# A fused decoder layer: broadcast matmuls of B over 128 rows, and a new instruction order on every engine

**Profiler page.** The page is one execution under the profiler, slowest core; times in us unless marked ns, Lnnn a source line. Parts: engine busy times, 40 slices in busy tenths (PEclk is TensorE's granted clock), DMA queues, the critical chain, the costliest instruction groups (busy, mean ns, idle before and its releaser), DMA issues.

```text
span 1871.1 us, 32124 instructions
## 1 busy us (share of the span) xinstructions
PE 1713.2 (92%) x11432; PEld 1213.9 (65%) x11432; DVE 1492.1 (80%) x2279; ACT 1550.3 (83%) x2339; POOL 1331.6 (71%) x743
## 2 busy tenths in 40 slices
PE   6457789999999999999999999999999999998997
PEld 2124456677766767677666767677676767777886
DVE  4888888888878898888878888788889898885321
ACT  4456588999979899898989999898989898987652
POOL 0998787787877878687878878688787877795000
PEclk8566799999999999999999999999999999999999
DMA  3111111111101211111111211121121211120000
GB/s 157 40 57 52 56 52 57 47 57 43 61 25 51 63 52 62 43 58 41 36 57 53 63 47 57 36 63 33 49 63 52 63 47 47 39 63 1 7 6 7
DMA packets 47194, 91.88 MB, mean 49 GB/s; under 512 B 5424, under 2 KB 5424, under 8 KB 46768
## 3 DMA queue, kind: packets, MB, share of 16 engines
q1 hardware_dynamic: 47024, 89.66, 15.2%
HBM read 84.92 MB, written 4.72 MB: 48 GB/s over the span
## 4 chain that ended last, share of the span: by engine, by line
PE 55%; ACT 24%; issue 9%; DVE 7%; POOL 4%; ACTq 0%; DVEq 0%; POOLq 0%
PE y_ps L399 18%; PE a_ps L546 6%; ACT hid L853 5%; ACT decay L844 5%; PE b_ps L577 4%; PE a_ps L450 3%; ACT L853 3%; PE h_ps L389 3%; ACT L844 3%; PE f_ps L389 2%; POOL state L1518 2%; PE a_ps L435 2%; DVE state L1328 2%; PE h_ps L391 2%; PE h_ps L390 2%
## 5 line engine op out<-in xcount | busy, mean ns | idle before, releaser
L1518 POOL TENSOR_TENSOR state<-state,c_all 128x1024 f32<-128x1024 f32 x256 | 624.1, 2443 | 268.2 <-DVE state L1328 242.6
L1328 DVE TENSOR_TENSOR_SCAN state<-decay,in_ps 128x1024 f32<-128x1024 f32 x256 | 584.6, 2284 | 58.0 <-ACT decay L844 30.9
L1527 POOL TENSOR_TENSOR ysum<-ysum,state 128x1024 f32<-128x1024 f32 x256 | 607.3, 2372 | 12.2
L399 PEld LDWEIGHTS y_ps<-w2s,hid 128*128 128x128 f32 x4096 | 497.2, 192 | 80.3 <-issue 65.8
L399 PE MATMUL y_ps<-w2s,hid 128*128 128x128 f32 x4096 | 527.3, 278 | 11.2 <-DVE acc L1304 11.2
L844 ACT ACTIVATE decay<-dt,par 128x504 f32<-128x504 f32 x512 | 338.0, 705 | 21.5 <-DVE state L1328 20.3
L1321 DVE TENSOR_TENSOR in_ps<-b_ps,du 128x1024 f32<-128x1024 f32 x256 | 313.1, 1223 | 35.9 <-PE b_ps L577 33.6
L853 ACT ACTIVATE hid<-h_ps,par 128x512 f32<-128x512 f32 x256 | 176.7, 690 | 75.7 <-PE h_ps L391 70.4
L1304 DVE SCALAR_TENSOR_TENSOR acc<-y_ps,par,acc 128x128 f32<-128x128 f32 x448 | 125.4, 342 | 100.6 <-PE y_ps L399 100.6
L853 ACT ACTIVATE hid<-f_ps,par 128x512 f32<-128x512 f32 x256 | 176.0, 688 | 23.5 <-PE f_ps L391 21.0
L577 PE MATMUL b_ps<-bc,select_r 48*128 48x512 f32 x256 | 134.4, 525 | 57.1 <-DVE in_ps L1321 56.9
(11 more groups left out here) (129 smaller groups left out, 2696.2 us busy)
## 6 DMA issues: line engine op xcount, KB each, us to landing
c_all<-c_rows SPq DMA_DIRECT2D x256, 256.0 KB, 3.4
xt<-x_t SPq DMA_DIRECT2D x16, 256.0 KB, 3.3
ctxs<-ctx_t SPq DMA_DIRECT2D x16, 256.0 KB, 3.6
xtok<-x_tok SPq DMA_DIRECT2D x16, 256.0 KB, 4.2
out<-acc SPq DMA_DIRECT2D x16, 256.0 KB, 4.8
hid<-w SPq DMA_DIRECT2D x1, 2048.0 KB, 9.7
w2s<-w SPq DMA_DIRECT2D x1, 2048.0 KB, 14.1
par<-params SPq DMA_DIRECT2D x1, 1005.5 KB, 4.9
```

The source lines that it names most:

```text
L399: mm = pe.matmul(y_ps[:, t * P:(t + 1) * P], hid[:, u % HID_RING, t * P:(t + 1) * P], w2s[:, u * D:(u + 1) * D], start=j == 0, stop=j == H ...
L1328: dve.tensor_tensor_scan(state_of(S, n).rearrange("p h t -> p (h t)"), decay[:, n % DECAY_RING].rearrange("p h t -> p (h t)"), in_ps[:].re ...
L1518: pool.tensor_tensor(h, h, c_all[:, n % C_RING, :].unsqueeze(1).to_broadcast([P, HALVES, TOK]), ALU.mult).then_inc(prod_done, 1)
L1527: pool.tensor_tensor(ysum[:, q], ysum[:, q], state_of(S, n), ALU.add).then_inc(add_done, 1)
```

**Timings so far.**

- time, median of 3 runs: 1868.38 us (1867.84 to 1872.5)
- profiled execution, its own time: 1872.92 us
- its span in the trace: 1871.1 us
- granted TensorE clock, mean: 0.955
- busy: TensorE (matmul): 1713.2 us (92%)
- busy: TensorE weight load: 1213.9 us (65%)
- busy: ScalarE: 1550.3 us (83%)
- busy: VectorE: 1492.1 us (80%)
- busy: GpSimd: 1331.6 us (71%)
- chain that ended last: PE 55%, ACT 24%, issue 9%, DVE 7%, POOL 4%

**Reference program.**

```python
# state-space block: 256 inner channels, 16 states
xz = einsum('bld,ed->ble', x, W_in); x_in, z = split(xz)
xc = silu(causal_conv4(x_in) + conv_b)
dt_lo, Bm, Cm = split(einsum('ble,fe->blf', xc, W_xp), [8, 24])
dt = softplus(dt_lo @ W_dt.T + b_dt)
h = exp(dt[..., None] * A) * h + dt[..., None] * Bm[:, :, None, :] * xc[..., None]  # over l
y = (h * C).sum(-1) + xc * D
x = layernorm(x + (y * silu(z)) @ W_out.T)
# cross attention on ctx: 16 heads of 8
x = layernorm(x + softmax(q k / sqrt(8)) v @ wo.T + bo)
# 8 experts of 512 hidden units, top 2
h = gelu(einsum('td,ehd->eth', x, fc1_w) + fc1_b)
x = layernorm(x + einsum('te,eto->to', combine, h @ fc2_w + fc2_b))
```

**Change tried.**

`select_r` and `bc` grow from 48 to 128 partitions; the rows above 48 are zero (of `select_r` from the parameters, of `bc` copied once from the zeroed `decay`), and each broadcast matmul takes all 128. `split_b`, which writes 48 rows of `bc`, stays. The lists of all five engines are permuted within the iteration, with the order of the attention's banks (`q1` before `comb`; in A_FILLED also `x0` before `pv3`). The diff is cut to its core; the lists below show the places spoken of later, and the other hunks move single calls in the same way.

```diff
-A_ORDER = [..., "sc10", "sc11", "comb", "q1",
+A_ORDER = [..., "sc10", "sc11", "q1", "comb",
...
-        select_r = sb("select_r", [48, NSTATE], F32R)
+        select_r = sb("select_r", [P, NSTATE], F32R)
-        bc = sb("bc", [48, 2, TOK], F32R)
+        bc = sb("bc", [P, 2, TOK], F32R)
...
-                pe.matmul(b_ps[:], select_r[:, n:n + 1].to_broadcast([48, P]), bc[0:48, q, :],
+                pe.matmul(b_ps[:], select_r[:, n:n + 1].to_broadcast([P, P]), bc[:, q, :],
                           start=True, stop=True).then_inc(b_ready, 1)
...
-            dve.tensor_copy(select_r[:], pc("select", 0, NSTATE, rows=48)).then_inc(setup["dve"], 1)
+            dve.tensor_copy(select_r[:], pc("select", 0, NSTATE)).then_inc(setup["dve"], 1)
+            dve.wait_ge(setup["dve"], 1)
+            dve.tensor_copy(bc[:], decay[:, 0]).then_inc(setup["dve"], 1)
```

TensorE's list, the `if` lines and what does not move left out:

```diff
+                    broadcast_b(S, 1 - p, 1)
                     hidden(it, O, 24)
-                    broadcast_b(S, 1 - p, 1)
...
                     v_proj(it, A, 0, 0)
+                    v_proj(it, A, 0, 1)
                     hidden(it, O, 28)
-                    v_proj(it, A, 0, 1)
...
                     hidden(it, M, 4)
                     hidden(it, M, 5)
-                    scores(it, A, 0, 0)
                     project(M, 0, 0)
-                    scores(it, A, 0, 1)
-                    broadcast_b(S, 1 - p, 6)
                     hidden(it, M, 6)
                     hidden(it, M, 7)
+                    scores(it, A, 0, 0)
+                    scores(it, A, 0, 1)
+                    broadcast_b(S, 1 - p, 6)
...
                     values(it, A, 0, 0)
+                    values(it, A, 0, 1)
                     project(M, 1, 3)
-                    values(it, A, 0, 1)
...
-                    values(it, A, 1, 0)
                     hidden(it, M, 13)
                     hidden(it, M, 14)
+                    values(it, A, 1, 0)
                     values(it, A, 1, 1)
                     scores(it, A, 2, 0)
+                    project_b2(M)
                     scores(it, A, 2, 1)
-                    project_b2(M)
...
                     project(M, 4, 0)
-                    broadcast_b(F, p, 0)
                     project(M, 4, 1)
...
                     project(M, 4, 3)
                     o_proj(it, A)
+                    broadcast_b(F, p, 0)
```

ScalarE's list, in the same way:

```diff
                     gelu(O, 28)
+                    gelu(O, 29)
                     step_decay(S, 1 - p, 3, 0)
                     step_decay(S, 1 - p, 3, 1)
-                    step_decay(S, 1 - p, 4, 0)
-                    gelu(O, 29)
                     gelu(O, 30)
                     gelu(O, 31)
...
                     gelu(M, 4)
                     gelu(M, 5)
+                    gelu(M, 6)
+                    gelu(M, 7)
                     step_decay(S, 1 - p, 6, 1)
                     step_decay(S, 1 - p, 7, 0)
                     step_decay(S, 1 - p, 7, 1)
                     step_decay(S, 1 - p, 8, 0)
-                    gelu(M, 6)
-                    gelu(M, 7)
                     step_decay(S, 1 - p, 8, 1)
...
                     gelu(M, 16)
+                    gelu(M, 17)
                     pt_copy(A, 3, 0)
+                    step_decay(S, 1 - p, 14, 1)
                     pt_copy(A, 3, 1)
-                    gelu(M, 17)
                     step_decay(S, 1 - p, 15, 0)
```

More of the change, by code:

```diff
@@ L340, in iteration @@
                     load_c(S, 1 - p, 7)
+                    load_c(S, 1 - p, 8)
+                    load_c(S, 1 - p, 9)
+                    load_c(S, 1 - p, 10)
+                    load_c(S, 1 - p, 11)
+                    load_c(S, 1 - p, 12)
+                    load_c(S, 1 - p, 13)
+                    load_xt(S, it, p)
+                    load_c(S, 1 - p, 14)
                 if A is not None:
@@ L359, in iteration @@
                     load_c(F, p, 2)
+                if O is not None:
+                    store_out(O, p)
+                if F is not None:
                     load_c(F, p, 3)
@@ L585, in iteration @@
                     pe.wait_ge(w2_in, 16)
-                if O is not None:
-                    hidden(it, O, 24)
                 if S is not None:
@@ L590, in iteration @@
                 if O is not None:
+                    hidden(it, O, 24)
                     hidden(it, O, 25)
@@ L612, in iteration @@
                 if O is not None:
+                    hidden(it, O, 30)
+                    hidden(it, O, 31)
                     project(O, 6, 1)
-                    project(O, 6, 2)
                 if A is not None:
                     out_proj(it, A, p, 0)
-                if O is not None:
-                    hidden(it, O, 30)
-                if A is not None:
                     out_proj(it, A, p, 1)
                 if O is not None:
-                    hidden(it, O, 31)
+                    project(O, 6, 2)
+                    project(O, 6, 3)
                 if S is not None:
@@ L638, in iteration @@
                 if O is not None:
+                    project(O, 7, 0)
                     project(O, 7, 1)
-                    project(O, 7, 2)
-                if A is not None:
-                    x1_transposed(it, A)
                 if M is not None:
@@ L645, in iteration @@
                 if A is not None:
-                    q_proj(it, A, 0)
+                    x1_transposed(it, A)
+                if O is not None:
+                    project(O, 7, 2)
+                    project(O, 7, 3)
                 if M is not None:
                     hidden(it, M, 1)
-                if O is not None:
-                    project(O, 7, 3)
+                if A is not None:
+                    q_proj(it, A, 0)
+                if S is not None:
+                    broadcast_b(S, 1 - p, 5)
                 if M is not None:
@@ L653, in iteration @@
                     hidden(it, M, 3)
-                if S is not None:
-                    broadcast_b(S, 1 - p, 5)
-                if M is not None:
                     hidden(it, M, 4)
                     hidden(it, M, 5)
+                    project(M, 0, 0)
+                    hidden(it, M, 6)
+                    hidden(it, M, 7)
                 if A is not None:
                     scores(it, A, 0, 0)
-                if M is not None:
-                    project(M, 0, 0)
-                if A is not None:
                     scores(it, A, 0, 1)
@@ L667, in iteration @@
                 if M is not None:
-                    hidden(it, M, 6)
-                    hidden(it, M, 7)
+                    project(M, 0, 1)
+                if F is not None:
+                    dt_proj(it, F, 0)
                 if A is not None:
@@ L672, in iteration @@
                     scores(it, A, 1, 1)
-                if F is not None:
-                    dt_proj(it, F, 0)
                 if M is not None:
-                    project(M, 0, 1)
                     project(M, 0, 2)
                     project(M, 0, 3)
+                if A is not None:
+                    q_proj(it, A, 1)
+                if M is not None:
+                    hidden(it, M, 8)
                     comb_transposed(it, M, 1 - p)
@@ L681, in iteration @@
                     broadcast_b(S, 1 - p, 7)
-                if A is not None:
-                    q_proj(it, A, 1)
+                if M is not None:
+                    project(M, 1, 0)
                 if F is not None:
@@ L686, in iteration @@
                 if M is not None:
-                    hidden(it, M, 8)
-                    project(M, 1, 0)
+                    project(M, 1, 1)
                 if A is not None:
                     probs_transposed(it, A, 0, 0)
-                if M is not None:
-                    project(M, 1, 1)
+                if S is not None:
+                    broadcast_b(S, 1 - p, 8)
                 if A is not None:
                     probs_transposed(it, A, 0, 1)
-                if S is not None:
-                    broadcast_b(S, 1 - p, 8)
                 if M is not None:
@@ L701, in iteration @@
                     values(it, A, 0, 0)
+                    values(it, A, 0, 1)
                 if M is not None:
                     project(M, 1, 3)
-                if A is not None:
-                    values(it, A, 0, 1)
-                    probs_transposed(it, A, 1, 0)
                 if S is not None:
                     broadcast_b(S, 1 - p, 9)
+                if A is not None:
+                    probs_transposed(it, A, 1, 0)
                 if M is not None:
                     hidden(it, M, 10)
+                    hidden(it, M, 11)
                 if A is not None:
                     probs_transposed(it, A, 1, 1)
-                if M is not None:
-                    hidden(it, M, 11)
-                    hidden(it, M, 12)
                 if S is not None:
                     broadcast_b(S, 1 - p, 10)
-                if A is not None:
```

(174 more changed lines are left out.)

80 lines of the change are left out of this document (13 added, 67 removed).

**Predicted.** TensorE was taken to bound the kernel between start and tail. Of up to 3.6 to 5.2 us a chunk from broadcasts and turns, about 3.1 was taken: 16 x 3.1 is 50 us, so 1868 becomes 1818 us, range 1785 to 1856.

**After the run.** The edit saved 5.3% of the run time.

| | before | after |
|---|---|---|
| time, median | 1868.85 us | 1771.61 us (1765.32 to 1775.99) |
| ratio, 95% interval | | 0.9474 [0.9439, 0.9508] |
| span of the profiled execution | 1871.1 us | 1772.5 us |
| granted TensorE clock, mean | 0.955 | 0.957 |
| busy: TensorE (matmul) | 1713.2 us | 1613.0 us |

The account below looks back on a forecast made before the run.

Parts of the forecast that it names:

- That TensorE bounds: Between the kernel's start and tail: TensorE is the limit, busy 679.6 of 700 us, 104.6 us of a 107.7 us chunk.
- a 48-row broadcast costs a turn into another shape and back: TensorE's broadcasts: 0.1 us on entry, 0.19 on exit; 128 rows save 0.2 to 0.3 us for each of 256.
- about five turns a chunk to 64-column weights are saved: TensorE's v_proj, scores and values: halves put together save turns of about 0.1 us, 8 us in all.
- ScalarE loses two table loads a chunk: ScalarE: eight Gelu blocks a chunk become seven, removing two loads of 1.28 us, 41 us of its work over 16 chunks.
- I take about 3.1, as ScalarE at 96 us and VectorE at 92 leave little room in a chunk of 103: Each chunk: about 3.1 us saved, 50 us over 16 chunks, with five in-order streams waiting on each other at new points.
- the discount: Each chunk's saving: taken as about 3.1 us where up to 3.6 to 5.2 us could go.
- The way to the other side: Broadcast 0, hidden 6 and 7: TensorE runs into 4 us of new waits a chunk, ending at 1885 us; slower 0.09.

**Why the prediction of 1818 us was wrong: the new order was priced at 8 us and gave 49.**

**The main cause.** TensorE's stream of matmuls sets most of the pace, and both parts of the change shorten it; neither takes the other's gain. The order also takes work off ScalarE and moves waits. The 128-row broadcasts alone took 49 us off (1820.71 us), the new order of all five lists alone, with 48 rows, took 49 us off (1820.76 us), and together they took 97 us (1771.61 us). In the steady part a chunk takes 100.3 us instead of 107.2, and TensorE's stream, estimated from the start distances of its matmuls, is 7.7 us a chunk shorter (6.3 to 8.2, by how kinds of matmuls are told apart), while the rest of the chunk is no shorter.

**That TensorE bounds, and that the clock plays no part:** right for the kernel before, where TensorE has 55% of the chain that ended last. From 600 to 1300 us it was 97% busy in both kernels, with a granted clock of 1.00. In the kernel after it is no longer alone: the chain is 31% ScalarE's, 30% TensorE's and 16% VectorE's.

**That a 48-row broadcast costs a turn into another shape and back, 0.2 to 0.3 us each and 50 to 75 us in all:** right in mechanism and in the size of the stream, which got 4.5 us a chunk shorter, 0.28 us a broadcast. Of these 72 us, 49 came through as time, at the lower edge. The start distances of 0.32 and 0.43 us around a broadcast between full matmuls became 0.23 and 0.23. With 96 rows the kernel took 1766.07 us, the same as with 128 within the noise, so it isn't that every count below 128 pays. The Trainium skill says in "TensorEngine Tiling (Array Packing)", section Tiling Modes, that a change of the tiling mode drains the TensorE, and that row tiling has modes of 64 and of 32 rows. The traces are in keeping with it: 48 rows pay, and 96 and 128 do not. That the 48 rows are put into such a mode is argued from this and not shown: a count between 48 and 96 wasn't tried, and 48, unlike 96, is no multiple of 32.

**That about five turns a chunk to 64-column weights are saved, at 0.1 us and 8 us in all:** six are saved, and with six put back the kernel took 9 us more, with intervals that overlap. Each lengthens TensorE's stream by about 0.3 us, but some two thirds of that came out of the rest of the chunk.

**That ScalarE loses two table loads a chunk:** right in count (18 a chunk became 16), but its worth was put at nothing in the sum. It was treated as a limit that moves out of the way. Two loads a chunk added to the kernel after cost 19 us for 44 us of ScalarE's work, so in that kernel ScalarE's work cost some 0.4 us for each us.

**The step that failed: "I take about 3.1, as ScalarE at 96 us and VectorE at 92 leave little room in a chunk of 103".** The chunk fell by 6.9 us, not 3.1, and the whole kernel by 97 us, 6.1 for each of 16 chunks. ScalarE ended at about 95 us and VectorE at 92 of busy time in 100.3 us, much as was worked out, but that did not stop the chunk: TensorE, ScalarE and VectorE were 97, 95 and 91% busy at once. Lifting the discount alone would not have been enough, as the most that the prediction allowed was 5.2 us a chunk, 83 us. The term that was mis-sized is the new order. It stood in the sum with 8 us for the turns and nothing else, and it gave 49 us by itself. The forecast gain of 50 us is what the 128-row broadcasts gave alone.

**The way to the other side, waits from the new order:** it did not come, but it is real. (Its time is also added up wrongly: 4 us a chunk over 16 chunks on top of 1818 is 1882 us, not 1885.) With the new lists of TensorE and ScalarE alone and 48 rows the kernel took 1903.0 us, 35 us more than before, and with TensorE's alone 2050.54 us. The new lists of VectorE, GpSimd and the DMA queue turn the loss of 35 us into the gain of 49.

**What stays open.** Where the order's 49 us come from is shown only in part. The turns (9 us) and the table loads (19 us) were priced one at a time in the kernel after, in which several engines share the path, so the 20 us that are left over aren't a measured term. That the lists match better is the likely source; which moved calls carry it wasn't tested.

**What to carry to other kernels.**

In a dense stream of full matmuls, a lone one over few rows can cost its neighbours too: read the distances of the starts on both sides, and if they are wide, try padding the contraction with zero rows (96 were enough here for 48). Two savings added up here although ScalarE was 94% busy with one of them in place, so busy shares alone are no ground for a discount: it needs a wait that shows it. Price a new order of the lists as a change of its own, not by the few effects that can be counted in it. And judge lists that were ordered together together: two of the five made the kernel slower, all five faster.

**What the runs showed of the hardware.**

A matmul of 512 columns over 48 rows between full matmuls of its own kind stood 0.32 us behind its predecessor and 0.43 us ahead of its successor, where one over 128 rows had 0.23 and 0.23 (and 96 rows the same). Its own length in the trace was hardly different (medians of 0.497 us with 48 rows and 0.494 us with 128 from 600 to 1300 us), so a table of lengths hides it. What padding saves depends on the neighbours. By lower quartiles of the start distances in the old order, with 48 and then with 128 rows, both sides together went from 0.75 to 0.46 us between two `hidden` matmuls, from 0.63 to 0.34 us between `project` matmuls (in 0.20 to 0.03, out 0.42 to 0.31), but only from 0.56 to 0.48 us between a matmul with 64-column weights (`values`) and a `hidden`.

One distance alone misleads. A full `hidden` matmul behind a `project` matmul (plain 32-bit operands) has its successor 0.32 us behind it and not 0.23, but it starts only 0.03 us behind its own predecessor, where the next `project` matmul would stand at 0.11. The two together are 0.35 us against 0.34 (0.11 and 0.23), so this change of kind costs next to nothing.

A table load shows 1.28 us, and what it adds is 1.4. ScalarE's timeline of the kernel before:

```profile
804.20 1.31 ACT L844 ACTIVATE decay<-dt,par 128x504 f32<-128x504 f32 x2
805.53 1.28 ACT L853 ACT_TABLE_LOAD   x1
806.82 0.69 ACT L853 ACTIVATE hid<-h_ps,par 128x512 f32<-128x512 f32 x1
```

The decays end at 805.51 and the Gelu starts 1.31 us later, where an activation without a load starts about 0.1 us before the end of the last. The Trainium skill, "ScalarE: Activation LUTs", section What ACT_TABLE_LOAD costs, states 1283 ns, which the trace has to the nanosecond, and a drain of about 1380 ns on top, 2.66 us in total, which this timeline doesn't show. By that figure two loads a chunk would be an estimated 85 us of ScalarE's time in 16 chunks, and by the timeline they are 45.

Where TensorE waits more, its granted clock is lower too: its mean was 0.957 in the kernel after, 0.933 with two new lists and 0.908 with one.
